# Issuing the next head group's projection weights before the weight-conversion copies

**Trace summary.** One profiled execution on the slowest core, in us unless ns is written; L12 is line 12 of the kernel. 1 busy time (PEld: TensorE's weight loads), 2 busy tenths in 40 slices (PEclk: granted clock), 3 DMA queues, 4 the chain that ended last, 5 costly groups with the idle time before them and its releaser, 6 DMA issues.

```text
span 3561.0 us, 26797 instructions; the slowest of 8 cores (3512.4 to 3561.0 us)
## 1 busy us (share of the span) xinstructions
PE 2087.6 (59%) x8174; PEld 789.4 (22%) x8330; DVE 911.4 (26%) x1224; ACT 558.8 (16%) x731; POOL 24.7 (1%) x36
## 2 busy tenths in 40 slices
PE   0233334454745474547454738588888888856845
PEld 0111111111211121112111213233333333322312
DVE  6122322532343334334433312101001100010011
ACT  1222221012401240124012402100010010000000
POOL 0000000000000000000000000000000000000000
PEclk9966667766976697669766968799999999978877
DMA  1523252008900890089108864432323232133333
GB/s 17 110 76 84 71 107 49 3 1 95 113 16 0 95 114 15 1 94 111 19 1 95 106 132 129 112 71 48 72 49 70 48 71 60 42 86 76 78 80 77
DMA packets 374105, 239.73 MB, mean 67 GB/s; under 512 B 344596, under 2 KB 355988, under 8 KB 366741
## 3 DMA queue, kind: packets, MB, share of 16 engines
q0 software_dynamic: 17936, 92.01, 21.4%
q1 hardware_dynamic: 356038, 146.00, 17.1%
HBM read 226.03 MB, written 85.98 MB: 88 GB/s over the span
## 4 chain that ended last, share of the span: by engine, by line
PE 48%; DVE 20%; DMA 11%; ACT 8%; issue 7%; another core or an unknown queue 3%; SPq 2%; DVEq 1%; ACTq 0%
PE ps_u__153 L1000 4%; PE ps_g__150 L1000 4%; PE ps_u__152 L1000 4%; PE ps_g__151 L1000 4%; DMA xst__34<-x_full 3%; DMA x1r__141<-x_scr 3%; ACT p_sb__73 L814 2%; SPq L75 2%; DVE act_sb__144 L1016 2%; DMA qpe_ext__66<-bnd_row__71 2%; DVE st__37 L335 2%; DVE p_sb__73 L821 1%; DMA xst__34<-x_q 1%; ACT hst__35 L352 1%
## 5 line engine op out<-in xcount | busy, mean ns | idle before, releaser
L821 DVE TENSOR_TENSOR p_sb__73<-p_sb__73,masks__17 128x512 bf16<-128x512 bf16 x256 | 108.9, 425 | 371.2 <-ACT p_sb__73 L814 368.5
L1000 PE MATMUL ps_g__150<-h2T__129,slab__145 128*128 128x512 bf16 x690 | 159.5, 381 | 13.9 <-DMA slab__145<-g_scr 12.1
L1016 DVE SCALAR_TENSOR_TENSOR act_sb__144<-ps_u__152,sup_c__8,gate_sb__147 128x512 bf16<-128x512 f32 x44 | 33.0, 751 | 512.5 <-PE ps_u__152 L1000 508.0
L1000 PE MATMUL ps_u__153<-h2T__129,slab__146 128*128 128x512 bf16 x689 | 157.7, 379 | 4.5 <-issue 1.1
L1000 PE MATMUL ps_u__152<-h2T__129,slab__146 128*128 128x512 bf16 x690 | 158.0, 379 | 3.8 <-issue 0.9
L1000 PE MATMUL ps_g__151<-h2T__129,slab__145 128*128 128x512 bf16 x689 | 158.0, 379 | 0.7
L393 PE MATMUL ps_c__49<-hwin__38,wdkv_sb__45 128*128 128x512 bf16 x61 | 21.1, 522 | 172.8 <-DMA hwin__38<-hst__35 141.1
L1060 PE MATMUL ps_d__156<-dslab__148,act_sb__144 128*128 128x512 bf16 x91 | 35.6, 391 | 141.9 <-DMA dslab__148<-d_scr 141.9
L419 PE MATMUL ps_r__47<-sqw__42,ones_cf__1 128*1 128x512 f32 x32 | 29.9, 1036 | 151.1 <-ACT sqw__42 L416 151.1
L335 DVE TENSOR_REDUCE st__37<-xst__34 128x1 f32<-128x2048 f32 x24 | 54.9, 2286 | 237.5 <-DMA xst__34<-x_full 166.1
L1010 ACT ACTIVATE gate_sb__147<-ps_g__150,sgate_c__7 128x512 bf16<-128x512 f32 x44 | 30.2, 687 | 536.8 <-PE ps_g__150 L1000 536.8
(11 more groups left out here) (474 smaller groups left out, 3506.9 us busy)
## 6 DMA issues: line engine op xcount, KB each, us to landing
g_scr<-wq_gate POOLq DMA_DIRECT2D x4, 5632.0 KB, 56.4
u_scr<-wq_up POOLq DMA_DIRECT2D x4, 5632.0 KB, 108.5
d_scr<-wq_down POOLq DMA_DIRECT2D x4, 5632.0 KB, 158.5
xst__34<-x_full SPq DMA_DIRECT2D x16, 1024.0 KB, 6.1
xst__34<-x_q SPq DMA_DIRECT2D x8, 1024.0 KB, 5.8
xqst__130<-x_q SPq DMA_DIRECT2D x8, 1024.0 KB, 5.5
wo_sb__128<-w_o POOLq DMA_DIRECT2D x2, 4096.0 KB, 41.0
x_scr<-x1st__131 SPq DMA_DIRECT2D x8, 1024.0 KB, 3.8
```

The source lines that it names most:

```text
L821: dep_v = QV.op(lambda v, pbuf=pbuf, midx=midx: v.tensor_mul(p_sb[:, pbuf:pbuf + 1, :], p_sb[:, pbuf:pbuf + 1, :], masks[:, midx:midx + 1, ...
L1000: return t.matmul(pp[:, :], slab[sb_i][:, c:c + 1, hcl * 128:(hcl + 1) * 128], h2T[:, c:c + 1, nt * 512:(nt + 1) * 512], start=(c == 0), s ...
L1016: a_d = QV.op(lambda v, hc=hc, nt=nt, gi=gi, pp=pp: v.scalar_tensor_tensor(act_sb[:, hc:hc + 1, nt * 512:(nt + 1) * 512], pp[:, :], sup_c[ ...
```

**Old kernel.**

| | before |
|---|---|
| time, median of 2 runs | 3549.14 us (3548.98 to 3549.31) |
| profiled execution | 3563.1 us, span of its slowest core 3561.0 us |
| spans of the 8 cores | 3512.4 to 3561.0 us |
| PE busy | 2087.6 us (59%) |
| DVE busy | 911.4 us (26%) |
| ACT busy | 558.8 us (16%) |
| chain that ended last | PE 48%; DVE 20%; DMA 11%; ACT 8%; issue 7%; another core or an unknown queue 3% |
| software DMA queue (issued by GpSimd) | 92.01 MB, 21.4% of 16 engines |

**Computes.**

```python
x = L0_attn_x                                  # (4, 2048, 2048) float32
h = layernorm(x)
q  = rmsnorm(h @ w_dq, g_q) @ w_uq             # 16 heads of 128 + 64 (rope)
kv = rmsnorm(h @ w_dkv, g_kv)
k_nope = kv @ w_uk                             # 16 heads of 128
v      = kv @ w_uv                             # 16 heads of 128
k_pe   = h @ w_kr                              # shared by the heads, rope
attn = softmax(causal(q_nope k_nope^T + q_pe k_pe^T) / sqrt(192))
x = x + (attn @ v) @ w_o
h2 = layernorm(x)
gate = silu(h2 @ ((wq_gate - 128) * s_gate)^T) # wq_*: int32 codes 0..255
up   =      h2 @ ((wq_up   - 128) * s_up)^T
y = x + (gate * up) @ ((wq_down - 128) * s_down)^T
```

**Patch.** The loads of group `grp + 1` are issued inside group `grp`, after its norm stage is queued and ahead of its conversion copies. The buffers have the same place and size; they are taken as soon as the buffers of `grp` are given back. The wait before the loads is the same one, `t_dend` of group `grp`.

```diff
+    next_w = None
     for grp in range(NGRP):
         if grp == 0:
             wuq_sb, wuk_sb, wuv_sb = wuq0_sb, wuk0_sb, wuv0_sb
             d_wg, s_wg = d_wg0, dW0
         else:
-            wuq_sb = al.sb("wuq_sb", [128, 6, HG * 192], BF16, side="right")
-            ...
-            QG.wait(tS, t_dend)
-            QG.dma(dW, wuq_sb[:, :, :], ...)
-            QG.dma(dW, wuk_sb[:, :, :], ...)
-            d_wg = QG.dma(dW, wuv_sb[:, :, :], ...)
+            wuq_sb, wuk_sb, wuv_sb, d_wg = next_w
             s_wg = dW
...
         if grp != 0:
             al.free("wuv_sb", "wuk_sb", "wuq_sb")

+        if grp + 1 < NGRP:
+            wuqN = al.sb("wuq_sb", [128, 6, HG * 192], BF16, side="right")
+            wukN = al.sb("wuk_sb", [128, 4, HG * NOPE], BF16, side="right")
+            wuvN = al.sb("wuv_sb", [128, 4, HG * VD], BF16, side="right")
+            QG.wait(tS, t_dend)
+            QG.dma(dW, wuqN[:, :, :],
+                   w_uq[:, (grp + 1) * HG * 192:(grp + 2) * HG * 192]
+                   .rearrange("(c p) f -> p c f", p=128))
+            QG.dma(dW, wukN[:, :, :], ...)
+            d_wgN = QG.dma(dW, wuvN[:, :, :], ...)
+            next_w = (wuqN, wukN, wuvN, d_wgN)
         QG.wait(tS, tS.n)
         for dst_p, src_p in cast_pieces[grp * 3:(grp + 1) * 3]:
             QG.dma(dD2, dst_p, src_p)
```

More of the change, by code:

```diff
@@ L568, in build_nc @@
         else:
-            wuq_sb = al.sb("wuq_sb", [128, 6, HG * 192], BF16, side="right")
-            wuk_sb = al.sb("wuk_sb", [128, 4, HG * NOPE], BF16, side="right")
-            wuv_sb = al.sb("wuv_sb", [128, 4, HG * VD], BF16, side="right")
-            QG.wait(tS, t_dend)
[L573 to L581, removed]
+            wuq_sb, wuk_sb, wuv_sb, d_wg = next_w
             s_wg = dW
@@ L754, in build_nc @@
             al.free("wuv_sb", "wuk_sb", "wuq_sb")
+        if grp + 1 < NGRP:
[6 more added lines that the diff above has]
+                   .rearrange("(c p) f -> p c f", p=128))
+            QG.dma(dW, wukN[:, :, :],
+                   w_uk[:, (grp + 1) * HG * NOPE:(grp + 2) * HG * NOPE]
+                   .rearrange("(c p) f -> p c f", p=128))
+            d_wgN = QG.dma(dW, wuvN[:, :, :],
+                           w_uv[:, (grp + 1) * HG * VD:(grp + 2) * HG * VD]
+                           .rearrange("(c p) f -> p c f", p=128))
+            next_w = (wuqN, wukN, wuvN, d_wgN)
         QG.wait(tS, tS.n)
```

**Outcome.** Run time went down by 0.82%.

The kernel after took 3530.46 us (median of 13 runs, lowest 3526.73), the kernel before 3560.68 us (median of 10, lowest 3548.98). The ratio is 0.9918, 95% interval 0.9901 to 0.9935, so the change takes off 0.0082 x 3560.68 = 29 us; the medians and extremes take in some executions with a lowered clock on one die, the ratio leaves them out. The forecast was 3516 us (3500 to 3533), a gain of 33 us.

A forecast was written before the change was run, and what follows sets the result against it. TensorE, out of work at the starts of groups 1 to 3, was held by late projection weights. Removing 31 us of waiting and 2 us of slow first matmuls gave 3549 - 33 = 3516 us, range 3500 to 3533.

The forecast's parts named there:

- The main cause: Start of groups 1, 2 and 3: TensorE's DMA waits for projection weights behind conversion copies, 44.8 us together, leave the path.
- The second wait under the first: First matmul of a group also waits for VectorE's reciprocal, multiply and hand-overs: 4.5 us each, 13.5 us of 44.8 stay.
- The clock at the group's start: First six matmuls of a group, 2.72 us after the long wait, may run faster after a shorter one: 2 us in all.
- The size on the core that sets the time: Starts of groups 1 to 3: of 44.8 us of DMA waits 13.5 us stay, so 31 us are gained.
- The strongest way to a slower kernel: Norm stage: small row transfers meet the early loads, adding 95 us, giving 3611 us; chance of slower by over 2%: 0.02.

**Why the prediction was right, and where its sum was off.**

**The main cause, as forecast.** The kernel became 29 us faster, and some 22 us of it on the cores that end last come from here. In the kernel before, the weights of head groups 1, 2 and 3 were queued behind 17 MB of conversion copies and landed 171 us after issue, just after TensorE had finished the group before; TensorE stood still for them three times, 44.8 us together on the slowest core. With the loads ahead of the copies they land in 12 to 17 us, and of each wait only 4.7 us for VectorE is left. Four measurements hold this up. With the loads between the second and the third copy, so that they move in the busy stage after all and land at 120 us, the ratio to before was 0.9918, that of the change. With the early loads kept and TensorE made to wait for a second set of the same loads behind the copies, the ratio was 1.0025 (0.999 to 1.0059). With one more copy of 320 rows ahead of the loads, each wait grew by 12.9 us on the later core of each pair (38.6 us in all), the spans of these cores by 38.5 us on average and the kernel's time, by the ratio, by 32 us (22 to 43). And the span of the norm stage did not move (70.4 us before and after), so no cost of the early loads is seen.

**The second wait under the first: right.** The prediction estimated that 4.5 us of each wait would stay, for VectorE's reciprocal (3.37 us), the multiply and the hand-overs. On every core it is 4.7 us.

**The clock at the group's start: wrong, 2 us.** The prediction gave 2 us for first matmuls that would run faster after a shorter wait. They did not: six matmuls took 2.72 us after 15.6 us of waiting and 2.72 us after 4.7 us. The view by stretches after (us, busy time and count of PE, PEld, DVE, ACT and POOL, granted clock, DMA share, GB/s) shows it:

```profile
960.00:974.00 14.00, 10.60 (x45) 3.44 (x43) 3.40 (x8) 7.05 (x12) 0.00 (x0) 1.00 0.36 77
974.00:979.30 5.30, 0.59 (x2) 0.15 (x3) 4.05 (x2) 0.00 (x0) 0.00 (x0) 0.62 0.00 0
979.30:982.00 2.70, 2.69 (x7) 1.00 (x8) 0.00 (x0) 0.00 (x0) 0.00 (x0) 0.50 0.00 0
982.00:991.00 9.00, 9.00 (x43) 3.91 (x40) 4.84 (x7) 0.00 (x0) 0.00 (x0) 0.99 0.00 0
```

The granted clock falls from 1.00 (2.4 GHz) to 0.50 (1.2 GHz) within the 4.7 us of waiting. The Trainium skill, in "TensorE: Matmul & The Clock Gate", section "Part 1: The HAM clock gate", says that 1.2 GHz is the state of an idle array, and the trace agrees.

**The size on the core that sets the time: off, and made up by something not forecast.** The prediction took off 31 us of waiting, the 44.8 us of one core less what VectorE keeps. But the cores run in pairs (0 and 1, 2 and 3, and so on), and in each pair one leads and the other is later. In the kernel before, the three waits added up to 26.1, 44.8, 35.0 and 38.1 us on the four later cores (36.0 on average) and to 50.3 us on average on the four leaders. With 14.1 us left, the later cores, which set the end, gained 21.9 us at the group starts and not 31. Another 6.4 us came where the prediction had put nothing: the wait for the output projection's weights fell from 56.0 to 49.6 us on the later cores. Together 28.3 us; the spans of the later cores fell by 25.6 us on average (3549.0 to 3523.4), and the timed ratio gives 29. The 2.7 us between the waits and the spans are spread over other stages of the two executions. The leaders gained 46.4 us, which nobody sees in the time of the slowest core. So the mechanism of the forecast was right, and that its sum came within 4 us of the gain is in part luck: two terms were too large by 9 and 2 us, and one of 6 us was missing.

**Where the 6.4 us came from.** Both cores of a pair load the weights of the output projection. The source is 16.8 MB of float32 per core, and the transfer converts it to 8.4 MB of bfloat16; the GB/s of the profile count the bfloat16 bytes, that is half of what is read from HBM. Before, core 4 issued this load at 2014.7 us and its first matmul on the weights began at 2064.6 us, 49.9 us later; core 5 issued at 2038.2 us and began at 2087.7 us, 49.5 us later. The rates on core 5 (columns as in the stretches above), before:

```profile
2045.00:2052.00 7.00, 0.00 (x0) 0.00 (x0) 0.00 (x0) 0.00 (x0) 0.00 (x0) 0.50 1.02 150
2052.00:2059.00 7.00, 0.00 (x0) 0.00 (x0) 0.00 (x0) 0.00 (x0) 0.00 (x0) 0.50 1.04 168
2059.00:2066.00 7.00, 0.00 (x0) 0.00 (x0) 0.00 (x0) 0.00 (x0) 0.00 (x0) 0.50 1.02 178
2066.00:2073.00 7.00, 0.00 (x0) 0.00 (x0) 0.00 (x0) 0.00 (x0) 0.00 (x0) 0.50 1.07 215
```

and after, when core 4 issued at 1976.8 us and began its first matmul at 2022.6 us, and core 5 issued at 2019.7 us:

```profile
2026.00:2033.00 7.00, 0.00 (x0) 0.00 (x0) 0.00 (x0) 0.00 (x0) 0.00 (x0) 0.50 1.06 215
2033.00:2040.00 7.00, 0.00 (x0) 0.00 (x0) 0.00 (x0) 0.00 (x0) 0.00 (x0) 0.50 1.06 215
2040.00:2047.00 7.00, 0.00 (x0) 0.00 (x0) 0.00 (x0) 0.00 (x0) 0.00 (x0) 0.50 1.06 214
```

The rate is 215 GB/s alone and 150 to 178 GB/s until the partner's load ends at about 2064 us; on core 4 it fell as well, from 215 GB/s to 153 and 174 GB/s from 2045 to 2059 us. With hardly any overlap, core 5 after began 43.9 us after its issue. The wait of TensorE follows the distance between the two issues (the rows below are a choice from the traced pairs, and the other pairs lie within about 2 us of the same course):

| kernel, cores | distance of the two loads | wait of the two cores |
|---|---|---|
| before, 2 and 3 | 15.6 us | 57.3, 57.3 us |
| before, 4 and 5 | 23.5 us | 55.1, 54.7 us |
| loads amid the copies, 2 and 3 | 24.4 us | 54.0, 54.3 us |
| early for group 1 only, 6 and 7 | 27.8 us | 54.7, 53.5 us |
| after, 2 and 3 | 39.3 us | 49.8, 50.9 us |
| after, 0 and 1 | 43.8 us | 50.7, 49.7 us |
| old wait put back, 4 and 5 | 16.1 us | 57.4, 56.6 us |

The wait for the weights had held the pairs together: it was longer on the leader (50.3 us in all) than on the later core (36.0). Measured at the first conversion copy of each group, cores 4 and 5 were 7.2, 6.7, 10.7 and 14.1 us apart before, and 10.1, 17.3, 23.7 and 34.5 us after. So at the issue of the output projection's load the distance of the pairs grew from 16 to 24 us to 39 to 44 us, and with the old wait put back it is 13 to 21 us and the wait for that load 56 to 57 us. No run changes the distance alone, so this part rests on the rates and on how distance and wait go together.

The Trainium skill, "HBM Reference", section "Specifications (TRN2)", says that the two cores of a pair share the bandwidth of one HBM domain, that a core alone gets more than its half (about 425 GB/s), and that with both streaming each gets about 358 GB/s. The trace agrees when the float32 bytes that are read are counted: 2 x 215 = 430 GB/s alone, and 2 x 150 to 2 x 178 = 300 to 356 GB/s together.

**The time against the ratio.** 3530.46 us is 14 us above the forecast. Of that, 11.5 us is the base: the prediction started from 3549 us, the median of two runs, and ten runs gave 3560.68 us. The gain itself was 29 us for 33 forecast.

**The strongest way to a slower kernel did not happen.** Small row transfers meeting the early loads would have cost up to 95 us by the prediction. The loads are over after 12 to 17 us, on the slowest core the first row transfer is issued 48 us after them, and the norm stage kept its 70.4 us.

**What stays open.** With the early loads for group 1 alone the times fell into two clusters, near 3533 and near 3557 us, and the pairs of one execution differed. A pair that gets far enough out of step loses its remaining waits without further changes; what decides whether it does was not found. The kernel before is split in the same way. In 11 of the 25 executions that the ratios of the experiments rest on the slowest core ended 10 to 12 us after its partner, and they took 3567 to 3583 us; in the other 14 it ended 17 to 30 us after it, and they took 3547 to 3561 us. With the loads moved between the second and the third copy, on the same chip, the distance was 25 to 43 us and the time 3529 to 3533 us. So the 29 us are an average, over some 22 us against the pairs that were already apart and some 42 us against those that were close. The gain of the change is its three waits, but a part of it can also be had by the distance of the two cores, and the runs do not split the two for each core.

**What to carry to other kernels.**

A queue that is served in order is a place in a line: a small load that someone will wait for belongs ahead of bulk work that nobody needs soon, and it is enough that it lands in time, at whatever hour. Before summing the waits that a change removes, look for the wait that lies under each, and take the waits from the cores that end last, over several of them and not from one alone: here the later cores of the pairs had 36 us of it and the leaders 50. Where two cores share HBM, a wait for a transfer can also tie them together in time, as it did here, and taking it away changes how their later transfers meet. And before a rate of a converting transfer is compared with a bandwidth, find out which side's bytes the profile counts.

**What the runs showed of the hardware.**

- A wait of 4.7 us already brought TensorE's granted clock from 1.00 down to 0.50; the next six 128x512 matmuls took 2.72 us, where the six two batches later took 1.29 us.
- A load that converts float32 to bfloat16 ran at 215 GB/s of bfloat16 (430 GB/s of float32 read) when its partner core was not loading, and at 150 to 178 GB/s (300 to 356 GB/s read) when both were.
- The last small row transfer of a group, 2 KB, took 15.54 us when it was issued just behind the conversion copies and 1.7 us in the median of all such transfers. TensorE of the later core of a pair waited 18.6 to 19.5 us for it at each of the four group loops after the change, that of the leader 10.7 to 13.6 us. The difference is some 8 us a group, and the distance of cores 4 and 5 grew by 32.8 us over the four groups (from 10.1 to 42.9 us), 8.2 us each; why the later core waits longer is open.
- The same change of one group out of three gave two clusters of executions, 16 to 34 us apart; in the shorter ones the slowest core ended 24 to 44 us after its partner, in the longer ones 11 to 23 us.
